# Transformer layer with routed experts on 8 cores: second expert layer with standing weights and moving tokens, results transposed back in float32

## The edit

The second layer takes the form of the first: 128x128 blocks of W2 stand and the tokens move, and the sums of eight blocks of 128 output columns alternate between two PSUM banks. ScalarE and VectorE take turns to add the bias and write them to SBUF in float32 (YS). TensorE transposes them back to rows of tokens, four 128-column blocks for each chunk and half; VectorE copies the first half and ScalarE the second to the rows that are scattered. The first half is transposed within the second layer, the second half within the next expert's first layer, or at the end. W2 is laid out anew on the host, the bias is one small load, and each chunk is scattered in whole rows. Declarations of semaphores and tensors are left out here.

```diff
@@ -34,8 +34,9 @@
 NF = 32
-YB = ((0, 1), (2, 3), (4,))
-NYB = 5
+YSB = (0, 1)
+TB = (2, 3, 4)
+NM = 8
 MID = 5
 NMID = 3
 NSLOT = 5
...
@@ -211,8 +212,8 @@
         XRF = XR[:].rearrange("p a d -> p (a d)")
         YT = [VB[:].rearrange("p c t -> p (c t)").bitcast(F32),
               XLT[:].rearrange("p c t -> p (c t)").bitcast(F32)]
-        YC = [XRF[:, 3072 + i * 512:3584 + i * 512] for i in range(2)]
-        B2 = [XRF[:, i * 1536:(i + 1) * 1536] for i in range(2)]
+        YS = XRF[:, 0:NM * COLS].rearrange("p (m t) -> p m t", m=NM)
+        YC = [XRF[:, 2560:3584], X1T[:].rearrange("p c t -> p (c t)")]
         RING = [WR[:, g, :, :].rearrange("p c m -> p (c m)") for g in range(4)]
         RING.insert(3, XA[:].rearrange("p a d -> p (a d)").bitcast(BF16))
...
@@ -255,10 +256,8 @@
             eg, i = divmod(u, NPC)
             if i < 4:
                 e.wait_ge(pCH, NF * eg + 8 * i + 8)
-            elif i < 7:
-                e.wait_ge(pPC, 3 * eg + i - 3)
             else:
-                e.wait_ge(pY, NYB * (eg + 1))
+                e.wait_ge(pYS, NM * eg + 2 * (i - 4) + 2)
         def further_rounds(e, one_round):
@@ -596,26 +595,33 @@
                 e.wait_ge(sPC[u % NSLOT], 16 * (u // NSLOT + 1))
                 return RING[u % NSLOT]
-            def chunk_sums(eg, ch, w2, i):
-                t0, n = CHUNKS[ch]
-                for jj in range(8):
-                    j = 8 * i + jj
-                    for h in range(2):
-                        lo = h * n if n < P else 0
-                        mm = e.matmul(PS[lo:lo + n, YB[ch][h % len(YB[ch])], :], HB[:, j, t0:t0 + n],
-                                      w2[:, jj, h * 512:(h + 1) * 512],
-                                      start=(j == 0), stop=(j == NF - 1), tile_position=(0, lo))
-                        if j == NF - 1 and (n == P or h == 1):
-                            mm.then_inc(pY, 1)
-                if i < 3 and ch == NCH - 1:
-                    mm.then_inc(pPC, 1)
+            def by_tokens(eg, h):
+                for ch, (t0, n) in enumerate(CHUNKS):
+                    e.wait_ge(aYS, 4 * eg + 2 * h + 2)
+                    e.wait_ge(vYS, 4 * eg + 2 * h + 2)
+                    if h == 1:
+                        e.wait_ge(vTT, NCH * eg + ch + 1)
+                    elif eg > 0:
+                        e.wait_ge(aTT, NCH * (eg - 1) + ch + 1)
+                    for i in range(4):
+                        mm = e.transpose(PS[0:n, TB[ch], i * P:(i + 1) * P],
+                                         YS[:, 4 * h + i, t0:t0 + n], IDF[:])
+                    mm.then_inc(pTT, 1)
+                    yield
+            def sized(r, ei, sums, toks):
+                if r > 0:
+                    return sums, toks
+                return (sums.shape_from_register(columns[ei]),
+                        toks.shape_from_register(columns[ei]))
             def expert(r, ei):
                 eg = NE * r + ei
                 turn_x = gather_tp(eg + 1) if ei + 1 < NE else iter(())
+                turn_y = by_tokens(eg - 1, 1) if ei > 0 else iter(())
                 e.wait_ge(vGT, NCH * (eg + 1))
                 for k in range(NF):
                     m = NF * eg + k
@@ -624,27 +630,35 @@
                     if m >= NMID:
                         e.wait_ge(aCH if m % 2 == 0 else vCH, (m - NMID) // 2 + 1)
                     for kc in range(DC):
-                        sums, toks = PS[:, MID + m % NMID, 0:COLS], XGF[:, eg % 2, kc, :]
-                        if r == 0:
-                            sums, toks = (a.shape_from_register(columns[ei]) for a in (sums, toks))
+                        sums, toks = sized(r, ei, PS[:, MID + m % NMID, 0:COLS],
+                                           XGF[:, eg % 2, kc, :])
                         mm = e.matmul(sums, w1[:, kc, (k % 8) * P:(k % 8 + 1) * P], toks,
                                       start=(kc == 0), stop=(kc == DC - 1))
                     mm.then_inc(pCH, 1)
+                    if k in (3, 5, 7):
+                        next(turn_y, None)
                 e.wait_ge(vCH, NF // 2 * (eg + 1))
                 e.wait_ge(aCH, NF // 2 * (eg + 1))
-                if eg > 0:
-                    e.wait_ge(vY, NYB * eg)
-                order = [(i, ch) for i in range(4) for ch in range(NCH)]
+                turn_y = by_tokens(eg, 0)
+                for m in range(NM):
+                    if m % 2 == 0:
+                        w2 = load_piece(NPC * eg + 4 + m // 2).rearrange("p (m j d) -> p m j d",
+                                                                          m=2, j=NF)
+                    if NM * eg + m >= 2:
+                        e.wait_ge(aYS if m % 2 == 0 else vYS, 4 * eg + m // 2)
+                    for j in range(NF):
+                        sums, toks = sized(r, ei, PS[:, YSB[m % 2], 0:COLS], HB[:, j, :])
+                        mm = e.matmul(sums, w2[:, m % 2, j, :], toks,
+                                      start=(j == 0), stop=(j == NF - 1))
+                    mm.then_inc(pYS, 1)
+                    if 1 <= m <= 3:
+                        next(turn_x, None)
+                    elif 4 <= m <= 6:
+                        next(turn_y)
                 if ei == NE - 1:
-                    order.sort(key=lambda ic: ic[1])
-                w2 = {}
-                for i, ch in order:
-                    if i not in w2:
-                        w2[i] = load_piece(NPC * eg + 4 + i).rearrange("p (j d) -> p j d", j=8)
-                    chunk_sums(eg, ch, w2[i], i)
-                    if ch == NCH - 1 and i < 3:
-                        next(turn_x, None)
+                    for _ in by_tokens(eg, 1):
+                        pass
             def experts(r):
                 for _ in gather_tp(NE * r):
...
@@ -721,15 +735,37 @@
                     with e.If_lt(done, w + 1):
                         rest(w, True)
+            def by_tokens(eg):
+                for ch, (t0, n) in enumerate(CHUNKS):
+                    to = YT[eg % 2][:, ch * 1024:(ch + 1) * 1024] if ch < 2 else YC[eg % 2]
+                    if eg >= 2 and ch == 0:
+                        e.wait_ge(sSC[eg % 2], 16 * NCH * (eg // 2))
+                    e.wait_ge(pTT, 2 * NCH * eg + NCH + ch + 1)
+                    e.activation(to[0:n, 512:1024], PS[0:n, TB[ch], :], AF.Copy).then_inc(aTT, 1)
+                    yield
             def experts(r):
                 for ei in range(NE):
                     eg = NE * r + ei
+                    turn_y = by_tokens(eg - 1) if ei > 0 else iter(())
                     for k in range(1, NF, 2):
                         m = NF * eg + k
                         e.wait_ge(pCH, m + 1)
                         e.activation(HB[:, k, :], PS[:, MID + m % NMID, 0:COLS], AF.Relu,
                                      bias=B1C[:, ei * NF + k:ei * NF + k + 1]).then_inc(aCH, 1)
+                        if k in (5, 7, 9):
+                            next(turn_y, None)
+                    for m in range(0, NM, 2):
+                        e.wait_ge(pYS, NM * eg + m + 1)
+                        e.activation(YS[:, m, :], PS[:, YSB[0], 0:COLS], AF.Identity,
+                                     bias=B2C[:, ei * NM + m:ei * NM + m + 1]).then_inc(aYS, 1)
+                for _ in by_tokens(NE * r + NE - 1):
+                    pass
...
@@ -1032,51 +1068,39 @@
                                   ).then_inc(vGT, 1)
                     yield
-            def results(eg):
-                k = 0
-                e.wait_ge(sB2[eg % 2], 16 * (eg // 2 + 1))
-                if eg >= 2:
-                    e.wait_ge(sSC[eg % 2], 16 * NCH * (eg // 2))
-                for ch in range(NCH):
-                    for h, b in enumerate(YB[ch]):
-                        k += 1
-                        e.wait_ge(pY, NYB * eg + k)
-                        if ch < 2:
-                            to = YT[eg % 2][:, ch * 1024 + h * 512:ch * 1024 + (h + 1) * 512]
-                        else:
-                            to = YC[eg % 2]
-                        add = (2 * (ch // 2) + h) * 512
-                        e.tensor_tensor(to, PS[:, b, :], B2[eg % 2][:, add:add + 512],
-                                        ALU.add).then_inc(vY, 1)
-                        yield
+            def by_tokens(eg):
+                for ch, (t0, n) in enumerate(CHUNKS):
+                    to = YT[eg % 2][:, ch * 1024:(ch + 1) * 1024] if ch < 2 else YC[eg % 2]
+                    if eg >= 2 and ch == 0:
+                        e.wait_ge(sSC[eg % 2], 16 * NCH * (eg // 2))
+                    e.wait_ge(pTT, 2 * NCH * eg + ch + 1)
+                    e.tensor_copy(to[0:n, 0:512], PS[0:n, TB[ch], :]).then_inc(vTT, 1)
+                    yield
             def experts(r):
                 for _ in gather_tp(NE * r):
                     pass
                 for ei in range(NE):
                     eg = NE * r + ei
```

(79 more changed lines are left out.)

## The program it belongs to

```python
x = x + attention(layernorm(x))            # 16 heads; only the diagonal of the softmax is used
x = x + experts(layernorm(x))
# attention: diag(softmax(Q K^T)) * V, then W_o
# experts, for xf = tokens x 1024:
logits = xf @ Wr.T + br
expert_idx = argmax(logits, axis=-1)                      # one of 8 experts for each token
h = relu(einsum('td,efd->etf', xf, W1) + b1[:, None, :])  # 4096 hidden units
y = einsum('etf,edf->etd', h, W2) + b2[:, None, :]
out = y[expert_idx, arange(tokens)]
```

## The kernel as it stood

| | |
|---|---|
| time, median of 3 runs (lowest) | 2590.63 us (2587.82) |
| the profiled execution: own time; span of its slowest core | 2588.46 us; 2586.6 us |
| spans of the 8 cores | 2574.1 to 2586.6 us |
| expert stage, from about | 2060 us to the end |
| PE busy in the whole span | 2096.4 us (81%) |
| DVE, ACT, POOL busy | 1008.5, 1946.1, 149.2 us |
| chain that ended last, by line | PE L607 (second layer) 10%, PE L630 (first layer) 9% |

### One profiled run, no edit

The page is one execution under the profiler, slowest core; times in us unless marked ns, Lnnn a source line. Parts: engine busy times, 40 slices in busy tenths (PEclk is TensorE's granted clock), DMA queues, the critical chain, the costliest instruction groups (busy, mean ns, idle before and its releaser), DMA issues. The chain is left out here.

```text
span 2586.6 us, 26615 instructions; the slowest of 8 cores (2574.1 to 2586.6 us)
## 1 busy us (share of the span) xinstructions
PE 2096.4 (81%) x10046; PEld 724.6 (28%) x10160; DVE 1008.5 (39%) x2502; ACT 1946.1 (75%) x2709; POOL 149.2 (6%) x202
## 2 busy tenths in 40 slices
PE   5877777887877788778777887777787599999998
PEld 2211121222111212111112221111111356666665
DVE  4224444445443454454444443443443311222221
ACT  2999999999999998999998989999999211111110
POOL 0000000000000000000001000000000101111101
PEclk9787686768677766776685758656555699999999
DMA  9999999999999999999991000040000379999985
GB/s 193 138 106 116 117 120 124 121 117 120 119 120 123 122 117 122 119 117 118 118 116 24 9 13 9 13 144 8 5 8 4 104 263 288 297 307 297 295 286 142
DMA packets 38860, 329.61 MB, mean 127 GB/s; under 512 B 8721, under 2 KB 9553, under 8 KB 26432
## 3 DMA queue, kind: packets, MB, share of 16 engines
q0 software_dynamic: 16000, 156.41, 51.8%
q1 hardware_dynamic: 22000, 171.30, 20.5%
q10 hardware_dynamic: 720, 0.08, 0.0%
HBM read 449.05 MB, written 157.63 MB: 235 GB/s over the span
## 5 line engine op out<-in xcount | busy, mean ns | idle before, releaser
L531 PE MATMUL PS<-AR 64*128 64x512 bf16 x3864 | 1084.4, 519 | 382.6 <-ACT EA L682 169.5
L682 ACT ACTIVATE EB<-PS 128x1536 bf16<-128x1536 f32 x580 | 871.9, 1503 | 50.2 <-PE PS L531 48.8
L682 ACT ACTIVATE EA<-PS 128x1536 bf16<-128x1536 f32 x580 | 873.2, 1506 | 32.2 <-PE PS L531 30.6
L531 PEld LDWEIGHTS PS<-AR 64*128 64x128 bf16 x3864 | 155.8, 100 | 1081.1 <-ACT EB L682 442.6
L730 ACT ACTIVATE AR<-PS,PROD 128x320 bf16<-128x320 f32 x128 | 67.5, 527 | 457.1 <-PE PS L630 457.1
L750 DVE TENSOR_SCALAR_CACHE_REDUCE YV<-PS 128x512 f32<-128x512 f32 x232 | 159.5, 687 | 358.9 <-PE PS L543 354.8
L340 PE MATMUL PS<-XLT,WR 128*128 128x512 bf16 x709 | 262.0, 452 | 15.6 <-issue 12.4
L607 PE MATMUL PS<-WR,AR 128*128 128x512 bf16 (+1 forms) x1223 | 226.4, 380 | 7.9 <-issue 7.1
L630 PE MATMUL PS<-AR,WR 128*128 128x0 bf16 x1600 | 178.1, 274 | 0.6 <-DVE AR L1030 0.6
L753 DVE SCALAR_TENSOR_TENSOR YV<-YV 128x512 f32<-128x512 f32 x232 | 160.5, 692 | 8.0
L754 DVE SCALAR_TENSOR_TENSOR YV<-YV 128x512 f32<-128x512 f32 x232 | 160.5, 692 | 7.9
(11 more groups left out here) (134 smaller groups left out, 1304.3 us busy)
## 6 DMA issues: line engine op xcount, KB each, us to landing
w1b<-w1t POOLq DMA_DIRECT2D x64, 1024.0 KB, 19.8
w2b<-w2t POOLq DMA_DIRECT2D x64, 1024.0 KB
WR<-w2b SPq DMA_DIRECT2D x26, 2048.0 KB, 12.5
WR<-w1b SPq DMA_DIRECT2D x25, 2048.0 KB, 14.7
XA<-w1b SPq DMA_DIRECT2D x7, 2048.0 KB, 10.8
XA<-w2b SPq DMA_DIRECT2D x6, 2048.0 KB, 16.1
XA<-x SPq DMA_DIRECT2D x16, 512.0 KB, 54.1
XR<-x SPq DMA_DIRECT2D x16, 512.0 KB, 60.2
```

Source lines behind the costliest of these rows:

```text
L531: mm = e.matmul(PS[:, (n % 2) * 4 + i, :], kb[w % 2][hp:hp + 64, gb // 2, t0 * P:(t0 + 1) * P], QB[w % 2][hp:hp + 64, ga // 2, :], start=T ...
L682: e.activation(EO[n % 2][:, 0:size * 512], scores, AF.Exp, accum_out=ZC[:, w % 2, r, i:i + 1]).then_inc(aE, 1)
```

## On the chip

New time over old: 0.9891, so faster.

The changed kernel takes 2562.34 us (median of 4 runs, 2559.05 to 2568.59) beside 2590.63 us before on the same chip: a ratio of 0.9891, interval 0.986 to 0.9921, 1.1% or about 28 us faster. One of the four runs before (2681.38 us), and further down two of seventeen and two of ten, were in a slower state that some executions show, and the ratios leave them out. In the profiled executions the slowest core is core 6 in both; its span went from 2586.6 to 2557.2 us, 29.4 us less. Its expert stage, from the first matmul of the first expert to the end, went from 535.8 us (2050.77 to 2586.6) to 507.1 us (2050.15 to 2557.2): 28.8 us, so nearly all of the gain is there.

What follows compares the result with a forecast made beforehand. The prediction took TensorE to bound the expert stage and summed 2588 - 49 (second layer) + 58 (transposes) - 3 (loads and wait) + 4 (end) = 2598 us. It forecast 2594 us, 8 times in 10 between 2562 and 2640.

Steps and rivals of the forecast that it cites:

- The second layer will cost 28.7 us like the first, 49 us saved over eight experts: Expert stage: the second layer, given the first layer's form, falls from 34.8 to 28.7 us per expert, saving 49 us.
- A float32 transpose costs 0.3 us, 58 us over eight experts: TensorE in the expert stage: 24 added float32 transposes per expert at 0.3 us cost 7.2 us, 58 us over eight.
- the prediction's own sum of 2598 us: Whole kernel: 2588 - 49 + 58 - 3 + 4 = 2598 us.
- The four in 1.02 us: Router's float32 matmuls, weight load 333 ns each: the nearest rows used to estimate the transpose price.
- the 98 ns for bf16: Weight load of a bf16 matmul, set against 333 ns for float32 when estimating the transpose price.
- 0.48 us: Estimated price of one float32 transpose on TensorE if it needs two passes.
- Dropping the bias loads and the last expert's wait gives 2 to 4 us: DMA queues: 0.75 MB less bias loads per expert and last expert's pieces in order give back 2 to 4 us.
- the 19 us that it called a wait of the last expert: Last expert's chain before the change: 19 us read as waiting for a weight piece.
- The evictions stay off the path: Expert stage: the evictions are short and stay off the path, with no term in the sum.
- The end grows by 4 us: Kernel end: second half's transposes and three scatters follow one another, 1.55 us to issue each, adding about 4 us.
- the case that the prediction named last: Float32 transposes near the 0.1 us of a bf16 matmul give about 2560 us; no separate chance given.
- The 0.83 for a time within 2%: Whole kernel: chance 0.83 of within 2%, beside 0.04 for faster and 0.13 for slower by over 2%.

## Afterwards

### Why the prediction was wrong

The main cause of the measured outcome is that the second layer now moves only as many columns as the expert has tokens. Before, it moved 512 weight columns for all 320 slots of the token buffer, whether filled or not: 34.8 us for each expert. With the tokens moving, the register's count applies to it too, and it took 25.6 to 31.4 us for an expert, 52.4 us less over the eight experts of the slowest core. The run that shows the cause: with all 320 columns moved in the new form the kernel took 2612.93 us, 50.6 us more than the changed kernel and 22 us more than the kernel before. The form alone, with its transposes, loses.

- **The second layer will cost 28.7 us like the first, 49 us saved over eight experts.** The size was right: 52.4 us. The reason was left out: the prediction took the first layer's time without saying why it was shorter than 34.8 us for the same arithmetic. It is the register that gives the number of columns, and only tokens that are missing from the 320 slots are saved. By the run with all 320 columns (about 35 us of second layer, and the transposes on top), an expert with 320 tokens would lose.
- **A float32 transpose costs 0.3 us, 58 us over eight experts.** This is the step that failed. It took 0.11 us, 21 us in all, and this error of 37 us turned a gain into a forecast of a small loss. With 21 us in place of 58 us the prediction's own sum of 2598 us becomes 2561 us; that this is within 2 us of the measurement is in part luck, as the smaller errors below cancel. The error had two parts. First, the prediction said that the trace held no such transpose. It did: the attention stage turns its rows with the same instruction, eight in 1.10 us at a granted clock of 1.00, 0.12 us each. Second, the rows taken instead, the router's float32 matmuls, ran at a granted clock of 0.50, while the expert stage runs at 1.00, and they are ordinary matmuls, two instructions each. Other matmuls of the router in the same trace, of the same shape but at 1.00, have a pitch of 0.11 us where those have 0.22 us, and weight loads of 192 ns where those have 333 ns; so the clock alone doubled the price. The four in 1.02 us were also read as 0.255 us each, with the end of the last one counted in, and the 98 ns for bf16 set beside them, which the earlier trace rows do not hold, are those of the expert stage at 1.00. With the turns as ordinary float32 matmuls at clock 1.00 the kernel took 2581.81 us, 19.5 us more than with the transposes: 0.22 us a turn, not 0.48 us. The Trainium skill ("TensorE: Matmul & The Clock Gate", section "Terms") calls the transpose mode of trn2 4 times faster for float32. In these runs, with 128 columns and a weight load for each, it is 2 times (0.11 against 0.22 us), and the measurement decides. The Trainium skill ("FP8 and Floating Point Precision", section "TensorE Precision Notes") gives true float32 four passes through the array. The trace shows two instructions for each matmul, and their sum of 0.22 us is twice the 0.11 us of the transpose.
- **Dropping the bias loads and the last expert's wait gives 2 to 4 us.** The size fits, the reading behind it does not. The kernel before with two of the eight bias loads took 2586.67 us, a ratio of 0.9989 (0.9979 to 1.0). With the loads put back into the changed kernel the time was 2563.85 us, 1.5 us more, with overlapping intervals. But on the slowest core the changed kernel waits no less for its pieces: 2.2 us, beside 1.5 us before. The 5 us that the rest of the stage did gain lie mostly in the short pieces of the chain around the transposes of the gathered tokens and between the layers, which the prediction did not count. And the 19 us that it called a wait of the last expert are a step of the chain that covers the landing of a weight piece, while TensorE went on with other matmuls; TensorE stood idle for 1.3 us of them, as the timeline of the kernel before shows:
```profile
2552.16 3.63 PE L607 MATMUL PS<-XA,AR 128*128 128x512 bf16 x15 [1.34 <-DMA XA<-w2b]
```
- **The evictions stay off the path.** Right: TensorE waits 0.7 us for ScalarE and 0.5 us for VectorE in the whole expert stage of the slowest core, before the tail.
- **The end grows by 4 us.** Mis-sized: from the second layer's last matmul to the end it went from 9.9 to 19.6 us, 8 us more without the transposes in it. The prediction counted the issues (5.2 us now, 1.6 us before), but not the landing: after the last issue it takes 11.7 us, before 7.4 us. That all three scatters are then in flight together may be the reason; it was not tried.
- **The range, 2562 to 2640 us, and the chances.** The measured 2562.34 us lies inside by only 0.3 us. What happened is the case that the prediction named last, transposes near the 0.1 us of a bf16 matmul and about 2560 us, and by the rows of the trace it should have been the likeliest. The 0.83 for a time within 2% fits the 1.1% measured, but a slightly slower kernel was forecast and a faster one came.

### What to carry to other kernels

Where a matmul has padding in one of its operands, make that operand the moving one and give its width at run time: the saving is the padding, and it must pay for turning the result back. Before pricing an instruction from another one that looks like it, search the trace for the same operation by the tile that it must read, such as the identity, and read the granted clock of the stretch that the row comes from. A step of the chain that is a DMA is not the time for which the engine stood idle: read the idle time in the timeline or in the waits. When a stage has become shorter with nearly the same bytes, look at the queues again: here, after a gain of 28 us, their share is at 0.99 to 1.01 for 300 us, and the next microseconds saved on TensorE may not show.

### What the runs showed of the hardware

- A float32 transpose of 128x128 on TensorE, in a group of four between bf16 matmuls, is one instruction and takes 0.11 us (four in 0.44 us) at clock 1.00, no more than a bf16 matmul of the first layer in the expert shown (27.7 us for 256, 0.11 us), which by the 0.136 us for 320 columns moves an estimated 255 columns.
- An ordinary float32 matmul with 128 columns is two instructions of 0.11 us each at clock 1.00, and with 8 columns it is no less. Its weight loads take 192 ns, those of the transpose 140 ns, those of bf16 98 ns. At a granted clock of 0.50 the float32 weight load takes 333 ns, and the pitch with 8 columns is 0.22 us.
- A DMA share of 0.99 to 1.01 over 300 us did not mean that the queues bounded the kernel: 6.3 MB more over the eight experts (0.79 MB each) raised the waits of TensorE for weight pieces from 2.2 to 7.6 us on the slowest core of the changed kernel, and the median time by 1.5 us, with overlapping intervals.
